# A decoder layer on eight cores: one transpose per query tile, work moved between blocks and engines, and even block widths

## The edit

The running maximum's two rows (even and odd key tiles) are merged by a VectorE reduction, so that `max_columns` makes one transpose for each of two query tiles in place of two, and `columns` reads 256 columns in place of 512. Blocks are 200, 232 or 234 wide. The normalize of the second batch before cross attention and that of the first batch before the last stage run on GpSimd; the first batch's quantization no longer runs there, but on VectorE as the second's. The second batch's "T2" goes from block 5 to 4 and its "q" from blocks 6, 7, 9, 10 to 5, 6, 8, 9; the folds "g" of blocks 4 and 8 go to the second slot of 4 and 7; "y" goes from block 10 to 11; "T3" and "F" of the first batch go into the last block. The DMA of `G_st` is issued behind those of `sums`, `o_st` and `r_st`. The first maxima of block 1 are taken from another bank, in another order.

```diff
-    WIDTHS = [[200, 200, 240, 240, 240, 240, 240], [240, 240, 240, 240, 240, 200, 200]]
+    WIDTHS = [[200, 234, 234, 234, 234, 232, 232], [232, 232, 234, 234, 234, 234, 200]]
...
-        for g, what in ((1, "S"), (2, "PT"), (3, "AO"), (5, "T2")):
+        for g, what in ((1, "S"), (2, "PT"), (3, "AO"), (4, "T2")):
             put(g, FIRST, what, 1, 0, WHOLE)
...
-        for g, j in ((4, 0), (8, 2)):
-            put(g, FIRST, "g", 0, j, OUT)
-            put(g, FIRST, "g", 0, j + 1, WHOLE)
-        for g, j in ((6, 0), (7, 1), (9, 2), (10, 3)):
+        for g, j in ((4, 0), (7, 2)):
+            put(g, SECOND, "g", 0, j, OUT)
+            put(g, SECOND, "g", 0, j + 1, WHOLE)
+        for g, j in ((5, 0), (6, 1), (8, 2), (9, 3)):
             put(g, FIRST, "q", 1, j, WHOLE)
-        put(10, SECOND, "y", 0, 0, OUT)
+        put(11, SECOND, "y", 0, 0, OUT)
...
-        put(13, LATER, "yh", 1, 3, WHOLE)
+        for what, n, j in (("T3", 0, 0), ("F", 0, 0), ("yh", 1, 3)):
+            put(13, LATER, what, n, j, WHOLE)
...
             for g in range(LASTB + 1):
+                if g == 3:
+                    normalize(1, 1, xn[1][:, :], x1[1][:, :], xn2_done)
+                elif g == 12:
+                    normalize(2, 0, xq[0][:, :], x2[0][:, :], xd_done)
+                    ffn_residual(0)
                 for p in range(TRIOS):
                     low(g, p)
...
                 chain.wait()
-                if j < PAIRS - 1:
-                    chain.mark(nc.vector.tensor_tensor(now, new, now, ALU.max))
-                else:
+                chain.mark(nc.vector.tensor_tensor(now, new, now, ALU.max))
+                if j == PAIRS - 1:
+                    chain.wait()
                     at_least(dve, cols_ready, g - APART)
-                    nc.vector.tensor_tensor(tops[:, :, 0:width], new, now, ALU.max).then_inc(tops_done, 1)
+                    nc.vector.tensor_reduce(tops[:, 0:width], now.rearrange("p a q -> p q a"), AX.X, ALU.max).then_inc(tops_done, 1)
...
-                nc.vector.tensor_reduce(neg_cols[:, :], banks[:, MISC, :].rearrange("p (t k) -> p t k", t=2),
+                nc.vector.tensor_reduce(neg_cols[:, :], banks[:, MISC, 0:2 * P].rearrange("p (t k) -> p t k", t=2),
                                         AX.X, ALU.max, negate=True).then_inc(neg_done, 1)
...
-                    if g == 4:
-                        normalize(1, 1, xn[1][:, :], x1[1][:, :], xn2_done)
                     columns(g + 1)
...
                 for t, query in enumerate(firsts(g)):
-                    for i in range(2):
-                        to = t * SLOT + i * P
-                        mm = nc.tensor.matmul(banks[:, MISC, to:to + P], tops[:, i, query:query + P], ident_r[:, :], start=True, stop=True)
+                    mm = nc.tensor.matmul(banks[:, MISC, t * P:(t + 1) * P], tops[:, query:query + P], ident_r[:, :], start=True, stop=True)
                 mm.then_inc(cols_ready, 1)
...
             for g in range(1, LASTB):
                 terms(g)
-                values(g - 1, range(0, 22))
+                values(g - 1, range(0, 24))
                 max_columns(g + 1)
-                values(g - 1, range(22, 28))
+                values(g - 1, range(24, 29))
                 row(g + 1)
-                values(g - 1, range(28, len(UNITS)))
+                values(g - 1, range(29, len(UNITS)))
```

More of the change, by code:

```diff
@@ L39, in decoder_layer @@
     NG = Q // GROUP
-    WIDTHS = [[200, 200, 240, 240, 240, 240, 240], [240, 240, 240, 240, 240, 200, 200]]
-    NB, WIDEST, SLOT = len(WIDTHS[0]), 240, 256
+    WIDTHS = [[200, 234, 234, 234, 234, 232, 232], [232, 232, 234, 234, 234, 234, 200]]
+    NB, WIDEST, SLOT = len(WIDTHS[0]), 234, 256
     BLOCKS = [(b, sum(WIDTHS[b][:k]), WIDTHS[b][k]) for b in range(B) for k in range(NB)]
@@ L47, in decoder_layer @@
     PIECE_AT = [0, PW, NK - PW]
-    YHEADS = [(0, 3), (3, 6), (6, 9), (9, 12), (12, 14), (14, 16)]
+    YHEADS = [(0, 3), (3, 6), (6, 9), (9, 11), (11, 14), (14, 16)]
     T_PARTS = [slice(0, 8 * P), slice(8 * P, NT)]
@@ L88, in decoder_layer @@
         tern = sb("tern", [D, D], I32)
-        wffn = sb("wffn", [D, D])
         scl = sb("scl", [P, 4])
@@ L117, in decoder_layer @@
         runs = sb("runs", [P, 2, WIDEST])
-        tops = sb("tops", [P, 2, WIDEST], F32R)
+        tops = sb("tops", [P, WIDEST], F32R)
         maxes = sb("maxes", [P, APART, 2, PIECES])
@@ L155, in decoder_layer @@
         xq = two("xq", [S, D])
-        xneg = sb("xneg", [S, D])
         tneg = sb("tneg", [D, S])
         tpos = sb("tpos", [D, S])
-        xdT = sb("xdT", [D, S])
         xdT_int = sb("xdT_int", [D, S], BF16)
@@ L257, in decoder_layer @@
         use_of("mt", 0, 0, WHOLE)
-        for i in range(2 * PIECES):
-            use_of("max", 1, i, (OUT, WHOLE)[i % 2])
-        use_of("mt", 1, 0, OUT)
+        for i in range(1, 2 * PIECES):
+            use_of("max", 1, i, (WHOLE, OUT)[i % 2])
+        use_of("mt", 1, 0, WHOLE)
         for g in range(LASTB + 1):
@@ L268, in decoder_layer @@
                 use_of("mt", g + 1, 0, WHOLE)
-        TAIL = [("T3", 0, 0, OUT), ("F", 0, 0, OUT), ("yh", 1, 4, WHOLE), ("yh", 1, 5, WHOLE), ("T3", 1, 0, OUT), ("F", 1, 0, WHOLE)]
+        TAIL = [("yh", 1, 4, OUT), ("yh", 1, 5, WHOLE), ("T3", 1, 0, OUT), ("F", 1, 0, WHOLE)]
         for item in TAIL:
@@ L402, in _ @@
             load_N(1)
-            freed(sp, USE["g", 0, 3])
-            for i, row, rows, k, to in STACKED:
-                sp.dma_start(G_st[to:to + rows, k, :, :], G[row:row + rows, 4 * i:4 * i + 4, 0:D]).then_inc(gst_in_s, 16)
             sp.wait_ge(o_evac, NB)
@@ L416, in _ @@
             sp.wait_ge(rrow_in_s, 16)
+            freed(sp, USE["g", 0, 3])
             for i, row, rows, k, to in STACKED:
@@ L419, in _ @@
                              rrow[i * GROUP:(i + 1) * GROUP].rearrange("(a q) -> a q", a=1).to_broadcast([rows, GROUP])).then_inc(rst_in_s, 16)
+            for i, row, rows, k, to in STACKED:
+                sp.dma_start(G_st[to:to + rows, k, :, :], G[row:row + rows, 4 * i:4 * i + 4, 0:D]).then_inc(gst_in_s, 16)
             for n in range(B):
@@ L502, in low, with normalize, ffn_residual @@
                                         in1=pr_hi[:, i % RING, 0:each, 0:width].bitcast(F32), op=ALU.subtract).then_inc(pool_lo_done, 1)
-            def ffn_input(n):
-                if n == 0:
-                    power(2, 0)
-                else:
-                    pool.wait_ge(xn3_done, 1)
-                nc.gpsimd.tensor_tensor(out=x2b[n][:, :], in0=x2[n][:, :], in1=fb_bc[:, :], op=ALU.add).then_inc(x2b_done, 1)
[L512 to L522, removed]
+            def normalize(i, n, dst, x, done):
+                power(i, n)
+                pool.wait_ge(rstd_done[i], n + 1)
+                nc.gpsimd.tensor_scalar(dst, x, mv[i][n][:, 0:1], rs[i][n][:, :], ALU.subtract, ALU.mult).then_inc(done, 1)
+            def ffn_residual(n):
+                nc.gpsimd.tensor_tensor(out=x2b[n][:, :], in0=x2[n][:, :], in1=fb_bc[:, :], op=ALU.add).then_inc(x2b_done, 1)
             def ones_head():
@@ L549, in _ @@
                 elif g == 3:
-                    power(1, 1)
                     split_T(1)
@@ L557, in _ @@
                         residual(n)
-                elif g == 8:
+                elif g == 9:
                     pool.wait_ge(ost_in_s, 16 * len(STACKED))
@@ L562, in _ @@
                     nc.gpsimd.tensor_tensor(out=o_st, in0=o_st, in1=r_st, op=ALU.mult).then_inc(on_done, 1)
[L563 to L567, removed]
+            pool.wait_ge(xn3_done, 1)
+            ffn_residual(1)
         @block.scalar
@@ L682, in _, with evacuated_first @@
             high_N(0, 1)
+            def evacuated_first(g):
+                return g == LASTB or any(area == OUT for *_, area in FILLS[g][SECOND])
             for g in range(LASTB + 1):
@@ L691, in _ @@
                         high(0, p)
-                elif g == LASTB or OUT in [item[3] for item in FILLS[g][FIRST]]:
+                elif evacuated_first(g):
                     evacuate(g - 2)
@@ L699, in _ @@
                                 high_q(n, i)
-                    if j == 1 and any(item[0] == "y" for item in FILLS[g][SECOND]):
-                        evacuate(g - 2)
                     if g == LASTB and j % 2:
                         high(g, j // 2)
-                if 2 <= g < LASTB and not any(item[0] in ("g", "y") for slot in FILLS[g] for item in slot):
+                if g >= 2 and not evacuated_first(g):
                     evacuate(g - 2)
-                for what, n, i, _ in FILLS[g][FIRST]:
+                for what, n, i, _ in FILLS[g][SECOND]:
                     if what == "g":
@@ L711, in _ @@
                         high(g, p)
+                if g == 8:
+                    act.wait_ge(ffn_in_s, 16 * 4)
+                    nc.scalar.activation(wffn_int[:, :], tern[:, :], ACT.Copy, bias=-1.0).then_inc(wffn_done, 1)
                 if g == 1:
```

(93 more changed lines are left out.)

## The computation

```python
x = x + self_attention(layernorm(x), wq, wk, wv)          # 100 tokens, width 128, rotary, causal
x = x + cross_attention(layernorm(x), ctx, Wq, Wk, Wv, Wo) + bo
#   16 heads of 64; 1444 keys of width 96; softmax over the keys
xn = layernorm(x)
x_int = clip(round(xn / scale), -127, 127)
x = x + (x_int * scale) @ (ternary_weight - 1).T + bias
```

## The kernel as it stood

| what | value |
|---|---|
| time, median of 3 | 185.09 us (184.89 to 185.17) |
| the profiled execution's own time | 185.08 us |
| its span, slowest core (core 0) | 183.3 us, granted clock 0.935 |
| its fastest core (core 1) | 174.5 us, granted clock 0.980 |
| PE busy | 165.0 us (90%) |
| DVE busy | 97.6 us (53%) |
| ACT busy | 105.3 us (57%) |
| POOL busy | 120.4 us (66%) |
| chain that ended last | PE 71%, DVE 12%, DMA 7% |

### One profiled run, no edit

The page is one execution under the profiler, slowest core; times in us unless marked ns, Lnnn a source line. Parts: engine busy times, 40 slices in busy tenths (PEclk is TensorE's granted clock), DMA queues, the critical chain, the costliest instruction groups (busy, mean ns, idle before and its releaser), DMA issues.

```text
span 183.3 us, 3568 instructions; the slowest of 8 cores (174.5 to 183.3 us)
## 1 busy us (share of the span) xinstructions
PE 165.0 (90%) x1355; PEld 154.5 (84%) x1355; DVE 97.6 (53%) x198; ACT 105.3 (57%) x198; POOL 120.4 (66%) x102
## 2 busy tenths in 40 slices
PE   7889999999999949997997999759979999999994
PEld 5668889898989849996996989659979999998883
DVE  2689726465743964414514697145116483837553
ACT  5427679596967827327527569436148394839510
POOL 2718959959599990596483773910994969599500
PEclk9999999999999995598599999995899999999999
DMA  5995440000000000000000002634000000000000
GB/s 106 240 249 191 129 126 6 0 2 0 4 2 4 0 0 0 4 0 0 0 0 4 0 0 57 161 96 134 0 5 0 0 4 0 0 0 4 0 15 11
DMA packets 5578, 7.10 MB, mean 39 GB/s; under 512 B 1218, under 2 KB 4506, under 8 KB 5562
## 3 DMA queue, kind: packets, MB, share of 16 engines
q1 hardware_dynamic: 5562, 6.88, 14.2%
HBM read 5.36 MB, written 0.11 MB: 30 GB/s over the span
## 4 chain that ended last, share of the span: by engine, by line
PE 71%; DVE 12%; DMA 7%; issue 3%; SPq 3%; ACT 3%; DVEq 0%; ACTq 0%
PE banks L1181 30%; PE banks L1268 23%; DMA wqk<-in_wqk 5%; DVE neg_cols L912 4%; PE banks L1229 3%; PE banks L1061 3%; DMA sums<-o_sb 2%; PE banks L1137 2%; DVE xn L754 2%; PE banks L1108 2%; SPq L406 2%; PE banks L1173 2%; PE banks L1240 2%; PE banks L1097 2%; PE banks L1039 1%
## 5 line engine op out<-in xcount | busy, mean ns | idle before, releaser
L501 POOL TENSOR_TENSOR pr_lo<-full,pr_hi 128x960 fp32r<-128x960 f32 (+3 forms) x39 | 77.6, 2002 | 31.2 <-ACT pr_hi L662 24.4
L654 ACT ACTIVATE full<-banks 128x480 f32<-128x480 f32 (+1 forms) x84 | 42.5, 555 | 20.5 <-PE banks L1181 19.7
L1181 PE MATMUL banks<-q_hi,cT_hi 96*128 96x240 f32 (+1 forms) x168 | 36.1, 299 | 6.0 <-DVE q_lo L785 5.9
L662 ACT ACTIVATE pr_hi<-full 128x960 fp32r<-128x960 f32 (+1 forms) x42 | 37.9, 974 | 0.1
L1181 PE MATMUL banks<-q_lo,cT_hi 96*128 96x240 f32 (+1 forms) x168 | 35.9, 298 | 0.0
L1181 PEld LDWEIGHTS banks<-q_hi,cT_hi 96*128 96x128 f32 x168 | 28.6, 212 | 6.6 <-issue 3.4
L1181 PE MATMUL banks<-q_hi,cT_lo 97*128 97x240 f32 (+1 forms) x168 | 30.7, 292 | 0.4 <-ACT q_hi L645 0.4
L1268 PE MATMUL banks<-pr_hi,cN_hi 128*97 128x240 f32 (+1 forms) x168 | 29.1, 287 | 0.0
L1181 PEld LDWEIGHTS banks<-q_lo,cT_hi 96*128 96x128 f32 x168 | 28.7, 214 | 0.0
L1268 PE MATMUL banks<-pr_hi,cN_lo 128*96 128x240 f32 (+1 forms) x154 | 27.1, 285 | 0.0
L1268 PE MATMUL banks<-pr_lo,cN_hi 128*97 128x240 f32 (+1 forms) x154 | 26.8, 281 | 0.0
(11 more groups left out here) (155 smaller groups left out, 186.2 us busy)
## 6 DMA issues: line engine op xcount, KB each, us to landing
cN_raw<-in_ctx SPq DMA_DIRECT2D x2, 528.0 KB
wqk<-in_wqk SPq DMA_DIRECT2D x2, 448.0 KB, 7.5
wvo<-in_wvo SPq DMA_DIRECT2D x2, 448.0 KB, 9.8
cT_raw<-in_ctxT SPq DMA_DIRECT2D x1, 576.0 KB, 4.7
cT_raw<-in_ctxT SPq DMA_DIRECT2D x1, 384.0 KB, 9.7
G_st<-G SPq DMA_DIRECT2D x2, 192.0 KB, 3.9
wqk<-o_sb SPq DMA_DIRECT2D x2, 150.0 KB, 2.4
wvo<-rrow SPq DMA_DIRECT2D x2, 150.0 KB, 2.7
```

Of the source, the lines that this page charges most:

```text
L501: nc.gpsimd.tensor_tensor(out=pr_lo[:, i % LOW_RING, 0:each, 0:width], in0=full[:, i % FULL_RING, 0:each, 0:width], in1=pr_hi[:, i % RING, ...
L654: nc.scalar.activation(full[:, i % FULL_RING, two_of, 0:width], scores_at[:, j, :, 0:width], ACT.Exp, scale=float(DH) ** -0.5).then_inc(ex ...
L662: nc.scalar.activation(pr_hi[:, i % RING, :, 0:width], full[:, i % FULL_RING, :, 0:width], ACT.Copy).then_inc(hi_done, 1)
L1181: mm = nc.tensor.matmul(scores_at[:, j, i, 0:width], keys[b][0:keys_rows, a * P:(a + 1) * P], queries[b][0:keys_rows, at:at + width], star ...
```

## Forecast, written ahead of the run

TensorE was taken to bound the kernel, busy 165.0 of 183.3 us. For the slowest core, 185.1 - 2.9 - 5.9 - 2.5 - 11 = 162.8 us; with 2.2 us added, the forecast was 165 us, range 161 to 171.

## Measured

Run time went down by 10.8%.

The changed kernel took 164.28 us (median of 4 runs, 164.06 to 164.38) beside 184.99 us (183.44 to 185.17) of the kernel before on the same chip. The ratio is 0.892, with a 95% interval of 0.886 to 0.898. On a second chip it was 163.57 beside 185.06 us, 0.887 (0.882 to 0.892).

What follows compares the result with a forecast made beforehand.

Steps and rivals of the forecast that it cites:

- The stop in block 4: Block 4: TensorE's 2.89 us wait for column maxima behind VectorE's 4.15 us normalize goes, with that work on GpSimd.
- The waits for q_lo: Three TensorE waits, 5.9 us together, should go because the second batch's q comes a block before its first use.
- The clock: Half-clock stretches behind block 4's stop and two later stops should go: about 11 us on the slowest core.
- What was added back: 2.2 us added for a few short waits, more GpSimd work before block 3's subtractions, and part of a clock drop.
- The merged maxima: Half of each block's four transposes goes, about 2.5 us over twelve blocks; VectorE's extra reduction covered by two value matmuls.
- The way to be slower: GpSimd holds the new reduction 2 to 4 us in each of twelve blocks, about 195 us; chance of slower 0.03.

## Afterwards

### Why the prediction was right, and where it was not

The main cause of the 20.7 us: short stops of TensorE are gone, and with them the stretches in which it ran at half its clock behind each stop. Setting the kernel before (span 183.3 us, TensorE busy 165.0, idle 18.3) beside the changed kernel with four transposes a block (161.2, 153.9, 7.3), both of which transpose alike, splits the gain nearly in half: 11.0 us less idle time, and 11.1 us less busy time. The busy part is the clock's: the granted clock of the slowest core was 0.935 before, which over 183.3 us makes some 11.9 us lost (an estimate), and is 1.000 on all cores after. Of the idle part, 2.9 us were the stop in block 4, 5.9 the waits for q_lo and 1.1 one for o_sb.

**The stop in block 4.** The prediction took 2.9 us off for a VectorE normalize of 4.15 us beside GpSimd's subtractions, and a slow stretch behind it. With that work moved to GpSimd alone, the kernel before gained 4.8 us (184.55 to 179.72; 4.1 between the fastest executions), and no core's clock fell in block 5. With the same normalize issued once more in block 4 of the changed kernel, it took 3.11 us, ended with GpSimd's subtractions, stopped TensorE for 2.29 us, and the kernel took 170.21 us in place of about 164. The Trainium skill, Advanced Engine Details and Errata, GPSIMD Details, states that GpSimd shares a read and a write interface with VectorE and conflicts with its instructions in a 2-port mode or with two SBUF inputs. The traces agree in part: the merge, a reduction with one SBUF input, was not held, at 0.64 us, and this normalize was; which of the two conditions it met no run here shows.

**The waits for q_lo.** The prediction took off 5.9 us, as q now comes a block before its use. That was right: no such wait is left, and with only the q products put back the changed kernel took 174.81 us, some 11 us more. In its profiled execution seven cores lost 3.5 us to the stops alone; the eighth lost 9.5 us more to the clock, and the slowest core is what counts. In the other three executions the clock fell on five to seven cores.

**The clock.** It was the largest term, 11 us, read as the excess of the slow stretches over like stretches at full clock; the two busy times above give 11.1. That stops are what brings it down was shown both ways: no core fell in block 5 once its stop was gone, and one added stop of 2.29 us brought six of eight cores to half clock. The Trainium skill, TensorE: Matmul & The Clock Gate, Part 1, What's actually happening, states that the throttled clock is the default and that activity releases it. The traces agree so far: each fall read here stood behind a stop, and the clock came back while TensorE worked.

**What was added back.** The prediction added 2.2 us for part of a drop that the worst core would keep. That was wrong: no core of the changed kernel shows any. It was luck that this margin nearly equals the 2.5 us of the next term, which were not gained: the two errors cancel, and so 165 came near 164.28.

**The merged maxima: the step that failed.** The prediction took off 2.5 us for two transposes in place of four in each of twelve blocks, and called VectorE's extra reduction covered by two more value matmuls. The cover is what failed. Against the same kernel with four transposes, on one chip, the merged one gained nothing: 163.57 us against 163.01. In blocks in which TensorE does not wait for the merge it saves 0.17 to 0.28 us, which would be about 2.5 us in twelve (an estimate), as forecast, though not for the reason given: the 24 transposes are only 1.0 us of TensorE's busy time, and another 1.4 us are pauses of 0.1 us before each block's row, which the longer reduction of 512 columns causes. But in six blocks TensorE waits for the merge, 2.5 us in all, and blocks with such a wait last 0.16 to 0.21 us longer. Once the stops were gone, VectorE's running maxima stood on the chain that ended last (its share rose from 12 to 15%), and the change put 0.64 us a block more on that very string.

**The way to be slower.** Had GpSimd held the merge as it held the normalize, the kernel would have lost. It did not: 0.57 to 0.64 us in all twelve blocks.

What was not taken apart: "y" a block later (a wait of 1.1 us for o_sb is gone), the DMA of the sums issued early (with the q products put back, the stop that had been 3.2 us long was 1.36), the block widths, and the last stage's quantization on VectorE were in no run by themselves.

### What to carry to other kernels

Where one engine bounds the kernel, price a short stop of it twice: its own length, and what the worst core may lose at the lower clock behind it; here 3.5 us of stops cost 11. Look for stops where a result is used in the same block that makes it, and where an engine's instruction lasts ten times its usual length beside another engine. And before handing a saving on the bounding engine to its feeder, check in how many blocks the feeder already comes last.

### What was not expected of the hardware

The same stop gave different clocks on the eight cores of one execution: after 2.29 us of standing still, two cores were at half clock for some 10 us, four for a shorter stretch, and two not at all (mean clocks 0.970, about 0.990 and 1.000). With the q products put back, stops of 1.5 us and less pulled down one core of eight, to 0.941, in one execution, and five to seven cores in each of the three others. So a kernel with such stops also scatters: the kernel before ran from 179.18 to 185.48 us on one chip, the changed one from 163.29 to 164.78.
